# P of tiles three and four transposed by DMA, tile three's softmax ahead of the first residual, and a new order of SyncE's transposes

**Profiler page.** The page is one execution under the profiler, slowest core; times in us unless marked ns, Lnnn a source line. Parts: engine busy times, 40 slices in busy tenths (PEclk is TensorE's granted clock), DMA queues, the critical chain, the costliest instruction groups (busy, mean ns, idle before and its releaser), DMA issues.

```text
span 323.6 us, 5766 instructions; the slowest of 8 cores (321.2 to 323.6 us)
## 1 busy us (share of the span) xinstructions
PE 306.6 (95%) x1848; PEld 154.9 (48%) x1848; DVE 159.6 (49%) x355; ACT 154.1 (48%) x293; POOL 67.4 (21%) x74
## 2 busy tenths in 40 slices
PE   4788999999999999999999999999999999998991
PEld 2534885444555444444444444444444444444440
DVE  2503422246477662361715562351715778665564
ACT  0403322122598745536444745536444764674453
POOL 0791008930000010101001402121111331320000
PEclk9999999999999999999999999999999999999997
DMA  5799999999999588632334433330333474533224
GB/s 147 180 166 293 165 176 161 165 169 175 166 164 189 105 156 146 150 66 19 147 65 128 101 133 65 130 68 8 124 65 101 97 180 148 130 67 97 88 76 194
DMA packets 58012, 41.79 MB, mean 129 GB/s; under 512 B 47464, under 2 KB 47488, under 8 KB 57984
## 3 DMA queue, kind: packets, MB, share of 16 engines
q0 software_dynamic: 10176, 25.69, 37.2%
q1 hardware_dynamic: 47808, 15.75, 24.2%
HBM read 34.09 MB, written 8.39 MB: 131 GB/s over the span
## 4 chain that ended last, share of the span: by engine, by line
PE 87%; DMA 7%; POOL 2%; DVE 1%; issue 1%; ACT 1%; DVEq 0%; SPq 0%; ACTq 0%; POOLq 0%
PE pb L298 26%; PE pb L367 18%; PE pb L328 17%; PE pb L391 16%; DMA row<-x 7%; PE pb L281 4%; PE pb L353 2%; PE pb L316 2%; POOL wq_sb L970 1%; PE pb L253 1%; PE pb L339 1%; PE pb L378 1%; DVE row L760 0%; ACT ao L501 0%; DVE row L779 0%
## 5 line engine op out<-in xcount | busy, mean ns | idle before, releaser
L367 PE MATMUL pb<-wo_sb,ao 128*128 128x512 bf16 x256 | 58.0, 380 | 1.3 <-ACT ao L501 1.3
L328 PE MATMUL pb<-wv_sb,xfm 128*128 128x512 bf16 x256 | 57.9, 379 | 0.0
L298 PE MATMUL pb<-xfm,wk_sb 128*128 128x512 bf16 x256 | 56.7, 379 | 0.0
L391 PE MATMUL pb<-swt_sb,cT 128*128 128x512 bf16 x240 | 53.9, 379 | 0.0
L962 POOL TENSOR_TENSOR row<-row,bo_bc 128x1024 f32<-128x1024 f32 x16 | 37.4, 2351 | 67.9 <-DVE pn L712 44.2
L298 PEld LDWEIGHTS pb<-xfm,wk_sb 128*128 128x128 bf16 x256 | 24.9, 98 | 29.6
L367 PEld LDWEIGHTS pb<-wo_sb,ao 128*128 128x128 bf16 x256 | 23.9, 98 | 28.9 <-issue 1.4
L328 PEld LDWEIGHTS pb<-wv_sb,xfm 128*128 128x128 bf16 x256 | 24.4, 98 | 26.4
L391 PEld LDWEIGHTS pb<-swt_sb,cT 128*128 128x128 bf16 x240 | 23.5, 98 | 28.3
L468 ACT ACTIVATE k_fm<-pb,bcol 128x512 bf16<-128x512 f32 x24 | 16.5, 687 | 40.4 <-PE pb L298 40.4
L519 ACT ACTIVATE r1c<-row,nm 128x1024 bf16<-128x1024 f32 x16 | 18.4, 1151 | 33.3 <-DVE nm L731 33.3
(11 more groups left out here) (73 smaller groups left out, 300.2 us busy)
## 6 DMA issues: line engine op xcount, KB each, us to landing
row<-x POOLq DMA_DIRECT2D x12, 512.0 KB, 5.0
y<-row POOLq DMA_DIRECT2D x12, 512.0 KB, 3.0
row<-x SPq DMA_DIRECT2D x4, 512.0 KB, 7.5
wq_sb<-wq POOLq DMA_DIRECT2D x8, 256.0 KB, 9.4
wk_sb<-wk POOLq DMA_DIRECT2D x1, 2048.0 KB, 31.0
wv_sb<-wv POOLq DMA_DIRECT2D x1, 2048.0 KB, 43.9
wo_sb<-wo POOLq DMA_DIRECT2D x1, 2048.0 KB, 56.0
stg<-x POOLq DMA_DIRECT2D x8, 256.0 KB, 30.7
```

The source lines that it names most:

```text
L298: mm = e.matmul(bank[:, :], wt[:, k * D + m * 128: k * D + (m + 1) * 128], xfm[g % 2][:, k * 512:(k + 1) * 512], start=(k == 0), stop=(k = ...
L328: mm = e.matmul(bank[:, :], xfm[g % 2][:, k * 512 + j * 128: k * 512 + (j + 1) * 128], wv[:, k * D + hf * 512: k * D + (hf + 1) * 512], st ...
L367: mm = e.matmul(bank[:, :], ao[t % 2][:, k * 128:(k + 1) * 128], wo[:, k * D + hf * 512: k * D + (hf + 1) * 512], start=(k == 0), stop=(k ...
L391: mm = e.matmul(bank[:, :], cT[t % NCT][:, k * 128:(k + 1) * 128], swt[:, k * D + hf * 512: k * D + (hf + 1) * 512], start=(k == 0), stop= ...
```

**Timings so far.**

| | before |
|---|---|
| time, median of 3 runs | 326.64 us (326.31 to 327.17) |
| the profiled execution's own time | 325.33 us |
| its span, slowest core | 323.6 us (cores 321.2 to 323.6) |
| TensorE busy | 306.6 us, 95% |
| VectorE busy | 159.6 us, 49% |
| ScalarE busy | 154.1 us, 48% |
| granted TensorE clock, mean per core | 0.992 to 0.997 |
| share of TensorE in the chain that ended last | 87% |

**Task.**

```python
# x: (8, 2048, 1024) f32; H = 8 heads of dk = 128; attention inside blocks of bs = 64 tokens
q, k, v = ((x @ W + b).reshape(B, nb, bs, H, dk) for W, b in ((Wq, bq), (Wk, bk), (Wv, bv)))
scores = einsum('bnqhd,bnkhd->bhnqk', q, k) * dk ** -0.5
out = einsum('bhnqk,bnkhd->bnqhd', softmax(scores), v).reshape(B, S, D)
x = layernorm(x + out @ Wo + bo)
x = layernorm(x + einsum('bsi,oi->bso', x, sign(weight)))   # weight: (1024, 1024)
```

**Modification.** The constant P_ON_PE goes from 4 to 2, so that only tiles 0 and 1 have P transposed on TensorE; tiles 2 and 3 go through `p_transpose` of SyncE, and the counts that `p_landed` returns start at tile 2. In slot 0 VectorE does the row sums and the normalization of tile 2's softmax before the two residual additions of tile 0 and not between and after them. In SyncE's order `p_transpose(2)` comes behind `x_transpose(9)`; `x_transpose(10)` comes ahead of `wf_transpose(2)`, and `p_transpose(3)` between `x_transpose(10)` and `c_transpose(0)`.

```diff
--- before.py
+++ after.py
@@ -31,7 +31,7 @@
 S_AHEAD = 2
 F_BEHIND = 3
 Y_BEHIND = F_BEHIND + 1
-P_ON_PE = 4
+P_ON_PE = 2
 SP_STORE = 12
 LAST = NT - 1
 LAST_PIECES = ((0, 512), (512, 768), (768, 1024))
@@ -218,7 +218,7 @@
 
         def p_landed(t):
 
-            return d_pT[t % 2], 16 * (t // 2 - 1)
+            return d_pT[t % 2], 16 * (t // 2)
 
         def wf_buf(i):
 
@@ -825,12 +825,15 @@
                     normalize(t - Y_BEHIND)
                 if 0 < t and t + S_AHEAD < NT:
                     softmax_in(t + S_AHEAD)
+                if t == 0:
+                    softmax_sum(S_AHEAD)
+                    softmax_out(S_AHEAD)
                 residual1(t, 0)
-                if t + S_AHEAD < NT:
+                if 0 < t and t + S_AHEAD < NT:
                     softmax_sum(t + S_AHEAD)
                 residual1(t, 1)
                 neg_mean1(t)
-                if t + S_AHEAD < NT:
+                if 0 < t and t + S_AHEAD < NT:
                     softmax_out(t + S_AHEAD)
                 if t >= F_BEHIND:
                     residual2(t - F_BEHIND)
@@ -891,11 +894,13 @@
                 e.dma_start(brt[base:base + 8, :], bh.rearrange("(p f) -> p f", p=8)).then_inc(d_b, 16)
             x_transpose(8)
             x_transpose(9)
+            p_transpose(2)
             wf_transpose(0)
             wf_transpose(1)
+            x_transpose(10)
+            p_transpose(3)
+            c_transpose(0)
             wf_transpose(2)
-            x_transpose(10)
-            c_transpose(0)
             wf_transpose(3)
             wf_transpose(4)
             wf_transpose(5)
```

**Forecast.** TensorE, 95% busy, was taken to bound the kernel: 1.07 us saved on two removed transpose blocks against a wait of about 2.5 us, net +1.45 us, giving 328.1 us, range 326.8 to 329.2.

**Effect.** New time over old: 1.0074, so slower.

| | before | changed |
|---|---|---|
| time, median of 5 runs each | 326.69 us (326.31 to 327.17) | 328.84 us (328.5 to 330.13) |
| ratio to before | | 1.0074, 95% interval 1.0051 to 1.0096 |
| span of the profiled execution | 323.6 us | 327.3 us |
| first attention block to the end of the last `ffn`, slowest core | 233.4 us | 237.1 us |
| TensorE busy | 306.6 us | 304.9 us |

The changed kernel is slower by 2.15 us, 0.74%. The spans differ by more, 3.7 us: the profiled execution of the kernel before took 325.33 us in all, under its median, and that of the changed kernel 328.80.

The account below looks back on a forecast made before the run.

Parts of the forecast that it names:

- The issue times: SyncE's queue: stands until 101.2 us for P of tile three, then six steps, x transpose of tile eleven near 109.4.
- The saving: TensorE: the two removed blocks of eight transposes, at 94.50 and 102.78, take 0.54 and 0.53 us, so 1.07 us goes.
- The wait: First q projection of the third group: ready at 109.98, x tile eleven lands near 112.5, TensorE stands about 2.5 us.
- the 0.5 us by which tile 3's normalization was taken to come sooner: VectorE: normalization ended at 101.71, will end near 101.2, as its output projection comes 0.5 us sooner.
- P of tile two lands well ahead of its reader: SyncE's order: softmax done near 88 us, its transpose takes a weight transpose's place and lands well before it is read.
- No further stall: Tile three's attention, wanted at 106.1, finds P landed near 104.5; last weight block, near 118.1, comes before its reader.
- The way to the other side: SyncE's queue passes the x transpose in time; only the 1.07 us saving remains, 325.6 us; chance of faster 0.13.

**Why the prediction was right, and which terms were off.**

The main cause of the measured loss is that TensorE waits for the transpose of x tile 11. SyncE issues all transposes in one order; the change put P of tile 3 ahead of it, SyncE stood, issuing nothing, from 99.31 to 101.38 us until that P was normalized, and the x transpose was issued at 109.65 us instead of 105.40, landed in 3.3 us, and TensorE waited 2.7 us for it at the first Q chunk of the third group. With that one transpose issued right behind the first centred tile's, two steps after P of tile 3's, and all else of the change kept, the wait was gone and the kernel took 325.82 us, against 328.84 for the changed kernel; the kernel before took 326.69 and 326.34 us beside the two.

- The forecast, 328.1 us in a range of 326.8 to 329.2, held the measured 328.84, and the direction was right. The size was short: a loss of 1.45 us was forecast and 2.15 measured.
- The issue times were right: P of tile 3 was put at 101.2 and came at 101.38, six steps of 1.36 us were to bring the x transpose to 109.4 and it came at 109.65; 0.18 us of both differences is only the later start of the core that was slowest after the change. A queue in program order can be summed step by step once it is known which step it stands for.
- The saving was mis-sized. The two removed blocks of TensorE transposes were priced at 1.07 us, from the start of each to the start of the block behind it. Whole slots (from one tile's attention to the next's) shrank by 0.45 and 0.44 us, 0.89 together, since the block behind the V projection starts 3.55 us after it where the transposes had started 3.46 us after it. A removed block is better priced by the period of a repeating slot with it and without it.
- The wait was mis-sized too. It was taken as 2.5 us, and the waiting chunk, the first Q chunk of the third group, came 2.87 us later behind the attention block of tile 3. From the core's first attention block it was to start after 29.25 us and started after 29.78: 0.07 us of that is the issue, 0.2 the landing (3.3 us and not 3.1), and 0.26 us passed between the landing and TensorE's start (109.65 + 3.3 = 112.95, start 113.21), a term the sum did not have. The net by that chunk is +1.8 to +2.2 us on the eight cores, not +1.45. These 0.53 us are the whole miss there: what TensorE saves ahead of the wait it waits longer, so the error in the saving drops out of the net, but for the 0.5 us by which tile 3's normalization was taken to come sooner (it came 0.63 us sooner after the first attention block).
- The clock was left out. The granted clock was 1.00 in the wait; on three of eight cores it fell to 0.50 behind it, and that chunk took 5.24 to 5.30 us instead of 3.62, 1.7 us more. The slowest core of the profiled execution was one of these, and it is the slowest that counts. How much of the median is due to this can't be split off from one trace: 1.8 to 2.2 us without it nearly cover the 2.15. The Trainium skill describes a clock gate with an idle level of 1.2 GHz and a busy level of 2.4 GHz (TensorE: Matmul & The Clock Gate, "Part 1: The HAM clock gate"); the 0.50 of full speed in the profile agrees with the lower one.
- "P of tile two lands well ahead of its reader" was too sure. It was issued at 90.57 us and took 6.4 us to land, at 97.0 us, for an attention block that started at 98.61. With the x transpose moved up, TensorE waited 0.43 us for it on one core.
- "No further stall" held for tile 3's attention (P landed at 104.6 us, wanted at 106.44) and for the first `ffn`, whose last weight block landed at 119.6 us and not near 118.1, but found TensorE late as well. With the stall removed one core waited 0.27 us there.
- The way to the other side that was named, that only the saving remains, near 325.6 us, is what the moved x transpose brought about: 325.82 us, though against the 326.34 us beside it the times alone do not resolve a gain (ratio 0.9966 to 1.0025).

It was the stand, more than the number of transposes. With weight block 2 put back ahead of x tile 10's transpose, where SyncE would have stood anyway, the count is unchanged and the time was 327.26 us, with waits of 1.37 to 2.00 us on seven cores. With only tile 3's P by DMA, one transpose fewer, it was 331.49 us. With only tile 2's P by DMA, so no stand but one transpose more than before, it was 327.16 us: three cores had no wait, five had 0.71 to 1.96 us, and on those five the x transpose took 4.1 to 5.8 us to land. That smaller part of the loss is slow landing, for a cause that no experiment settles.

**What to carry to other kernels.**

When a transfer is added to an engine that issues in program order, look past the transfer itself: write down when its source is ready, add the steps behind it, and compare the last of them with its reader's start. Put transfers with ready sources and early readers ahead of the one that makes the engine stand; here one moved line was worth 2.5 to 3 us (328.84 against 325.82 us, and 2.7 when each is set against the kernel before beside it). And what a new TensorE wait costs can be more than its length, as the clock may be halved behind it.

**What the hardware showed that was not expected.**

- The clock fell behind waits of 2.5 to 3.9 us on some cores and not on others with the same wait: in the changed kernel, at 2.5 to 2.9 us, on three of eight (halved after 2.51, not after 2.91), with tile 3's P alone by DMA, at 3.4 to 3.9 us, on six of eight, behind the one wait of 2.94 us with weight block 2 put back, and in the experiments on none of the twelve cores with a wait of 0.7 to 2.0 us. What decides between two cores with the same wait is not shown.
- A DMA transpose of a 128x1024 bf16 tile took SyncE 1.22 to 1.26 us to issue and 3.1 to 3.5 us to land, for x tile 11 before and after the change and for P of tile 3, on all eight cores. Between 90 and 97 us, on the slowest core of the changed kernel, the same instruction for P of tile 2 took 2.87 us to issue and 6.4 us to land.
- Transposes ran slow beside 16 KB packets that the profile lists as kind instruction. With only tile 3's P by DMA one began beside weight blocks 4 and 5 on all eight cores, and these took 3.3 to 3.8 us to issue instead of 2.6 to 2.7; with only tile 2's P by DMA one began while the x transpose was under way on the five cores where it took 4.1 to 5.8 us to land. On the slowest of these landings the DMA engines moved 26 GB/s for 2 us, behind 208 GB/s in the stretch ahead. On one of the five (landing 4.9 us) no single packet took long, so the account is not complete, and no run moved an instruction packet by itself.
